# Layer-norm roots in groups of two blocks in every second pass of the front stage, their last two steps one place earlier, and a raw copy behind each high part in the first pass

### What is the reference?

```python
m = jnp.mean(x, axis=axis, keepdims=True)
v = jnp.var(x, axis=axis, keepdims=True)
xn = (x - m) / jnp.sqrt(v + eps)
...
x = input_tensor @ Wx.T            # input_tensor is xn
x = jax.nn.silu(_causal_conv(x, conv_w, conv_b))   # 4 taps
b = (x @ Wb.T).reshape(bsz, seq, HEADS, STATE)
c = (x @ Wc.T).reshape(bsz, seq, HEADS, STATE)
dt = jax.nn.softplus(x @ Wdt.T + b_dt)
```

### What does the change do?

Five edits:

- `GROUPS` from block 5 on holds two blocks a group (the last one), and `ROOT_AT` is the even passes 0 to 12: seven roots in place of five, all with their scratch in PSUM.
- `conv` makes the statistics four blocks ahead, from pass 0 to pass 10, where it made them five ahead from pass 1 to pass 9. The separate `block_stats(5)` and `block_stats(6)` of pass 0 are gone.
- Steps 6 and 7 of a root stand ahead of the two `lo_part` instructions, each one place earlier.
- The wait for `thin_copied` in `guess` now applies to all roots but the first (they share PSUM banks with the thin products).
- In pass -1 ACT copies a half right behind its high part.

```diff
-    GROUPS = ((0, 1), (1, 2), (2, 3), (3, 5), (5, 8), (8, 11), (11, 14), (14, 16))
+    GROUPS = ((0, 1), (1, 2), (2, 3), (3, 5), (5, 7), (7, 9), (9, 11), (11, 13), (13, 15), (15, 16))
...
-    ROOT_AT = (0, 2, 5, 8, 10)
+    ROOT_AT = (0, 2, 4, 6, 8, 10, 12)
...
-            at = ROOT_AT[g - EARLY]
-            return root_t[(at // 2 + 1) % 2] if at % 2 == 0 else (var, sq)
+            return root_t[(ROOT_AT[g - EARLY] // 2 + 1) % 2]
...
             def conv(b, m, g=None):
-                ahead = 1 <= b - 1 and b + 5 < NB
+                ahead = 1 <= b and b + 4 < NB
...
-                    stats(b + 5, m)
+                    stats(b + 4, m)
...
-                    means(b + 5)
+                    means(b + 4)
...
                         for k in range(KT):
-                            lo_part(b + 2, k)
                             if g is not None:
                                 root(g, 6 + k)
+                            lo_part(b + 2, k)
...
-                    elif b == 0 and m in (0, 2):
-                        block_stats(5 + m // 2)
...
-                if at >= 2 and at % 2 == 0:
+                if at >= 2:
                     act.wait_ge(thin_copied, at // 2)
...
                     for k in range(KT):
                         hi_part(b + 2, k)
+                        if b == -1:
+                            nc.scalar.activation(x2[1][:, k, :], ps_t[k][:, :], ACT.Copy).then_inc(early_copied, 1)
                 if b == -1:
-                    for k in range(KT):
-                        nc.scalar.activation(x2[1][:, k, :], ps_t[k][:, :], ACT.Copy).then_inc(
-                            early_copied, 1)
                     deviation(2)
```

More of the change, by code:

```diff
@@ L111, in phase_front @@
         rstd, nmr, inv, dev = (sb(n, [P, NT]) for n in ("rstd", "nmr", "inv", "dev"))
-        var, sq = (sb(f"stat_t{i}", [P, 3 * CH]) for i in range(2))
+        var, sq = (sb(f"stat_t{i}", [P, CH]) for i in range(2))
         warm, magic = sb("warm", [P, 2]), sb("magic", [P, 1])
@@ L117, in phase_front @@
         ps_thin = (ps_c, ps_dt)
-        LATER = 3 * CH
+        LATER = 2 * CH
         root_t = [[bank[:, PAIR * CH + i * LATER:PAIR * CH + (i + 1) * LATER] for i in range(2)] for bank in ps_thin]
```

### What does the profiler show before the change?

One profiled execution on the slowest core, in us unless ns is written; L12 is line 12 of the kernel. 1 busy time (PEld: TensorE's weight loads), 2 busy tenths in 40 slices (PEclk: granted clock), 3 DMA queues, 4 the chain that ended last, 5 costly groups with the idle time before them and its releaser, 6 DMA issues.

```text
span 1261.3 us, 26172 instructions
## 1 busy us (share of the span) xinstructions
PE 1247.5 (99%) x10161; PEld 1036.4 (82%) x10161; DVE 929.5 (74%) x1852; ACT 614.0 (49%) x1272; POOL 766.4 (61%) x660
## 2 busy tenths in 40 slices
PE   8999999999999999999999999999999999999999
PEld 4666677888888888888888888788899999899998
DVE  7999877777676577676776756998777766777676
ACT  6999974434443444343443434534443332544453
POOL 4888845345444476665766656566666663567773
PEclk9999999999999999999999999999999999999999
DMA  9699749453454533545435444575454544799995
GB/s 290 236 346 348 312 184 209 139 163 126 136 172 137 168 127 126 160 154 173 127 127 159 145 149 152 164 199 103 92 116 88 97 94 89 226 327 332 333 325 174
DMA packets 122203, 231.05 MB, mean 183 GB/s; under 512 B 19168, under 2 KB 85984, under 8 KB 113760
## 3 DMA queue, kind: packets, MB, share of 16 engines
q1 hardware_dynamic: 108928, 212.08, 49.9%
q0 software_dynamic: 12288, 17.05, 8.1%
q10 hardware_dynamic: 864, 0.24, 0.1%
HBM read 147.81 MB, written 81.53 MB: 182 GB/s over the span
## 4 chain that ended last, share of the span: by engine, by line
PE 84%; DVE 8%; POOL 3%; ACT 2%; issue 2%; DMA 1%; SPq 0%; DVEq 0%; ACTq 0%; POOLq 0%
PE ps L1277 26%; PE ps L1616 9%; PE ps L1873 8%; PE ps L2107 7%; PE ps L2086 7%; PE ps L1332 5%; PE ps L1401 4%; PE ps L1413 3%; PE ps L1364 3%; PE ps L1347 2%; PE ps L1381 2%; PE ps L645 2%; POOL acc L572 1%; POOL xn L564 1%; DMA x_dram<-x 1%
## 5 line engine op out<-in xcount | busy, mean ns | idle before, releaser
L1244 ACT ACTIVATE decay<-tap,ncum 128x128 f32<-128x128 f32 x344 | 105.4, 389 | 123.4 <-POOL tap L1157 123.4
L1801 POOL DMA_INDIRECT ffn_dram<-ob,idx x64 | 110.0, 1719 | 82.6 <-DVE ob L1720 68.3
L1075 DVE TENSOR_TENSOR yb<-ps,yb 128x256 f32<-128x256 f32 x128 | 48.3, 419 | 144.7 <-PE ps L1413 142.3
L1835 ACT ACTIVATE mid<-ps,b_up 128x512 f32<-128x512 f32 x96 | 66.0, 690 | 155.6 <-PE ps L1616 140.6
L1186 POOL TENSOR_SCALAR yb<-x,dcol 128x512 f32<-128x512 f32 x64 | 46.5, 728 | 144.9 <-DMA y_dram<-yb 96.4
L1163 POOL TENSOR_TENSOR x_lo<-x,x_hi 128x512 fp32r<-128x512 f32 x56 | 74.9, 1337 | 80.0 <-ACT x_hi L1230 79.9
L1174 POOL TENSOR_TENSOR c_dec<-cT,ecum_row 128x512 f32<-128x512 f32 x64 | 88.6, 1384 | 38.7 <-PE ps L1413 30.3
L1277 PE MATMUL ps<-x_hi,w_hi_c 128*128 128x512 f32 x240 | 99.6, 415 | 0.0
L1277 PE MATMUL ps<-x_hi,w_hi_b 128*128 128x512 f32 x240 | 99.5, 415 | 0.0
L1962 POOL TENSOR_SCALAR yc<-yc,gn_scale,gn_shift 128x512 f32<-128x512 f32 x56 | 76.1, 1373 | 33.7 <-DMA yc<-y_dram 33.7
L1277 PE MATMUL ps<-x_lo,w_hi_c 128*128 128x512 f32 x240 | 94.3, 393 | 0.0
(11 more groups left out here) (323 smaller groups left out, 4003.4 us busy)
## 6 DMA issues: line engine op xcount, KB each, us to landing
tap<-cum_dram SPq DMA_DIRECT2D x43, 512.0 KB, 5.3
x_dram<-x SPq DMA_DIRECT2D x16, 1024.0 KB, 5.3
x<-x_dram SPq DMA_DIRECT2D x16, 1024.0 KB, 5.8
ecum_row<-ecum_dram SPq DMA_DIRECT2D x128, 128.0 KB, 3.0
y_dram<-yb SPq DMA_DIRECT2D x16, 1024.0 KB, 7.4
yc<-y_dram SPq DMA_DIRECT2D x16, 1024.0 KB, 6.9
cum_row<-cum_dram SPq DMA_DIRECT2D x21, 512.0 KB, 5.6
rows_dram<-xn SPq DMA_DIRECT2D x16, 512.0 KB, 3.0
```

The lines of the kernel that those rows point to most:

```text
L1244: n = nc.scalar.activation(decay[g % 2][:, h, :], cum_row[g % NR][:, h, :], ACT.Exp, bias=t.ncum[:, g, h:h + 1])
L1801: pool.indirect_dma_start(out=t.ffn_dram, out_offset=bass.IndirectOffsetOnAxis(ap=t.idx[:, e, h * HC + c:h * HC + c + 1], axis=0), in_=ob[ ...
```

### How long did it take before?

| what | value |
|---|---|
| median of 3 runs | 1263.18 us (1263.0 to 1263.61) |
| the profiled execution's own time | 1263.46 us |
| its span, first to last instruction | 1261.3 us |
| mean granted TensorE clock | 0.999 |
| PE busy | 1247.5 us, 99% |
| DVE, ACT, POOL busy | 74%, 49%, 61% |

### What did the forecast say?

The prediction took PE (99% busy) to bound the kernel, DVE passes 0 and 1. Copies -0.43, statistics -1.7 and roots +0.7 gave -1.4 us, from a median of 1263.18 to 1261.8 us, 8-in-10 range 1259.8 to 1264.2.

### Faster or slower?

New time over old: 0.9983, so close to no change.

| | before | after |
|---|---|---|
| median (22 runs each, same chip) | 1263.18 us | 1261.14 us (1259.56 to 1262.34) |
| ratio after to before | | 0.9983, interval 0.9977 to 0.9990 |
| profiled execution, its span | 1263.46, 1261.3 | 1260.22, 1258.1 |

The changed kernel is 2.0 us faster (by the interval 1.3 to 2.9), a move of 0.17%. The forecast was 1261.8, 1.4 faster; the measured time lies inside the range.

What follows compares the result with a forecast made beforehand.

Steps and rivals of the forecast that it cites:

- What bounds the kernel: Front stage: DVE sets the pace in passes 0 and 1; PE's floor is 17.97 us per later pair of passes.
- Copies, -0.43: Pass -1: an earlier first copy frees POOL and DVE's polish step, so the start of pass 0 moves 0.43 us earlier.
- Statistics, -1.7: Pass 0: one block of statistics less on DVE, 1.7 us gained by the start of pass 2, bounds 1.3 to 2.0.
- The charge of 0.3 for step 2: Pass 0: the root's step 2 now meets POOL's last_tap and may wait, 0.3 us lost, chosen between 0 and 0.42.
- The lower TensorE clock: 30 to 40 us: PE's clock averages 0.83; left out, since PE still waits for DVE behind the slow matmuls.
- Steps 6 and 7: Root passes: POOL's 0.57 wait for nmr shrinks to 0.1 or 0.2; step 7 may wait up to 0.2 for POOL's tap.
- the second rival: Each root pays what pass 8's paid: pairs 2 to 9 lose 1.15 each, 1264.9 us; decides from 0.85 per pair; chance 0.12.
- Roots, +0.7: Passes 2 to 13: roots cost 0.5 us for each pair from 2-3 to 8-9; all pairs together 0.7 net lost.
- Pair 10-11: Passes 10 and 11: 0.95 as before plus 0.85 for the moved statistics, 1.8 us lost, bounds 0.95 and 2.65.
- Pair 12-13: Passes 12 and 13: PE loses 0, but ACT is full and takes 0.47 more for the guess; 0.2 us charged.
- Sum: Whole front: -0.43 - 1.7 + 0.7 = -1.4 us, with pass 14 starting at about 154.5.

Runs made afterwards that it cites:

- x0_pieces_h: Changed kernel with root step 1 written twice, block 0's normalized-token store early, and block 0's activation load in four quarters: 1257.33 us, ratio 0.9951.
- steps_late: Changed kernel with steps 6 and 7 of a root put back behind the two low parts: 1263.45 us, ratio 0.9999 to the kernel before.
- steps_alone: Kernel before with one part of the change alone, a root's steps 6 and 7 ahead of the two low parts: 1264.61 us, ratio 1.0007.
- stats_old: Changed kernel with the statistics of before, five blocks ahead and blocks 5 and 6 in pass 0: 1262.64 us, ratio 0.9997 to the kernel before.
- h_twice: Changed kernel with root step 1 written a second time, into PSUM, so step 2 reads one SBUF operand: 1258.76 us, ratio 0.9962 to the kernel before.

### Why was the prediction right or wrong?

**What bounds the kernel: right.** Pass 0 and 1 followed DVE, the pairs PE with DVE as tight; 17.97 was PE's floor (pair 12-13 of `x0_pieces_h` takes it exactly).

**Copies, -0.43: missed in the profiled execution.** L211's wait went as forecast, but I asked only which of POOL and DVE came later, not which other wait the normalization has. It waits for block 0's store as well; 0.06 was left. "If another wait took over at 25.90, the gain would be 0" named the case without looking for it. In four of the eleven traces with the copies moved the store had landed, and 0.42 came.

**Statistics, -1.7: held as a net** of 1.8, within 1.3 to 2.0: from the normalization to pass 2 the kernel before takes 22.52, the changed one 20.69. The statistics alone are worth 2.2, above the bound, and steps 6 and 7, charged nothing, cost 0.2 (20.51 in `steps_late`) to 0.4 (22.88 in `steps_alone`, for 22.52). The charge of 0.3 for step 2 in pass 0 was right in kind: it took 0.39 there. The lower TensorE clock between 30 and 40 us (0.83 in the earlier trace rows, 1.00 after) was rightly left out: with the same code for passes 0 and 1 behind the normalization, `steps_alone` ran that stretch at 1.00 and `stats_old` at 0.83, and they took 22.88 and 22.86.

**Steps 6 and 7: the wait was right, its worth was not worked out.** POOL's wait fell to 0.13, as forecast. That step 7 would meet the tap was right too: it waited 0.03 in pass 2 and 0.2 in pass 12, where it ends with the tap (143.54 + 1.29 = 144.83; 144.47 + 0.38 = 144.85):

```profile
143.54 1.29 POOL L568 TENSOR_TENSOR acc<-acc,tap 128x512 f32<-128x512 f32 x1 [0.96 <-DVE acc L296]
```

```profile
144.47 0.38 DVE L246 SCALAR_TENSOR_TENSOR nmr<-moment,rstd 128x4 f32<-128x4 f32 x1
```

But I gave the move no term of its own. It is what kept the second rival away: in `steps_late` each pair from 2 to 9 loses 0.95 or more, above the 0.85 from which that rival decides, and the gain is gone.

**Roots, +0.7: 0.92, right in kind.** The cause was as argued, DVE without cover, and PE waits for DVE's taps. The price was 0.65 for 0.5, inside 0.31 to 0.81. Its largest part, 0.45, is step 2's wait for POOL, which I had seen in before at 0.42 but put among eight steps. Pair 10-11 came out near the forecast (1.55 for 1.8) partly by luck: the load from DRAM that I did not see cost 0.9 of it, and the statistics that I charged 0.85 cost something, some 0.5, only while ACT waited behind that load. The same store wait stands in before; I read it there as a late store behind a late normalization. It was the load, as far as the changed kernel's runs tell; in the kernel before I did not move it. Pair 12-13 lost 0.09 for 0.2.

**Sum.** By the terms the front was to shorten by 1.4 (they put pass 14 at 154.65, where I wrote 154.5), and it did by 0.97: 0.24 is missing in passes 0 and 1, 0.2 in the pairs. Larger errors cancelled: the four root pairs lost 0.6 more than forecast, pairs 10-11 and 12-13 0.36 less. The median moved further, 2.0 for 1.4. With block 0's store in time the front would be some 0.36 shorter still, an estimate from 11.51 and 11.15, that is 1.3. What is beyond that I can't place: start-up and the stages behind pass 14 differ by as much between kernels that have the same code there. So the time inside the range does not confirm the terms.

The Trainium skill's page "SBUF — State Buffer", section "Who interferes with whom", whose rule had step 7 wait (it did, until the tap ended), has a second rule for what `h_twice` makes of step 2: "A DVE instruction with at most one SBUF input, outside the 2-port perf modes, does not contend with GpSimd". Its 0.16 beside a running tap agrees; the part on the modes no run here shows.

### What carries over to other kernels?

When a wait is removed from an instruction, list all its other waits (buffers, stores, other engines) with the time at which each is met; the gain ends at the second latest. If that is the landing of a DMA, look at several executions: here it was last in seven traces of eleven. Before charging a slow stretch to the work placed there, look at which DMA is queued ahead of the store or load that is waited for: moving it shows whether the loss moves along. A small vector instruction with two SBUF operands beside a busy GpSimd was worth an extra write to PSUM here.

### What did the runs show of the hardware?

- One instruction more on a full DVE made the kernel 2.4 us faster (1261.14 to 1258.76; 22 and 5 runs): step 2 took 0.61 to 0.66 in the changed kernel's passes 2 to 10, 0.16 to 0.17 with one operand in PSUM.
- A 1 MB load ahead in the same queue made the next 1 MB store land 8.6 to 8.7 us after its issue in place of 5.5 to 5.6, in either of two places; behind the first quarter of it the store landed in 5.6. The Trainium skill's page "DMA: Bandwidth & Descriptors", section "Two DMAs through the same engine are not ordered", says that within one queue of one DMA engine descriptors start in order, though they are pipelined; the delay is in line with that.
- Issuing the store of block 0's normalized tokens ahead of four other DMAs, some 3 us earlier, did not make it land clearly sooner: it took 8.8 to 8.9 us from its issue (four traces) in place of 5.9 to 6.1 (ten traces).
